# Attention: the output projection of a head pair as one step over 512 tokens in one turn, instead of two steps of 256 tokens in two turns

## What was changed

`project(n, half)` becomes `project(n)`. The table of turns that have a projection changes with it. Pairs 0 to 6 had one half in turn 3 of the next round and the other in turn 1 of the round after that; the whole pair is now in turn 3. Rounds 12 to 14 had a half in every turn; they now have a whole pair in turns 0 and 2. Pair 14 had its halves in turns 2 and 3 of the last round; the whole is now in turn 2.

```diff
--- before.py
+++ after.py
@@ -149,12 +149,10 @@
 
 
 
-PROJECT_AT = {divmod((n + 1) * ROUND_TURNS + PROJECT_TURN + 2 * half, ROUND_TURNS): (n, half)
-              for n in range(PAIRS - 1) for half in range(2)}
-for piece in range(12):
-    PROJECT_AT[divmod((PAIRS + 4) * ROUND_TURNS + piece, ROUND_TURNS)] = (PAIRS + piece // 2, piece % 2)
-for half in range(2):
-    PROJECT_AT[ROUNDS - 1, ROUND_TURNS - 2 + half] = (ROUNDS - 2, half)
+PROJECT_AT = {divmod((n + 1) * ROUND_TURNS + PROJECT_TURN, ROUND_TURNS): n for n in range(PAIRS - 1)}
+for later in range(6):
+    PROJECT_AT[divmod((PAIRS + 4) * ROUND_TURNS + 2 * later, ROUND_TURNS)] = PAIRS + later
+PROJECT_AT[ROUNDS - 1, ROUND_TURNS - 2] = ROUNDS - 2
 
 
 LAST_PAIR_AT, LAST_PAIR_COPY_AT = (PAIRS, PROJECT_TURN), (PAIRS, 2)
@@ -772,7 +770,7 @@
                 pe.wait_ge(inverted, k + 2)
                 use(n, 2 * i + 1, r_l[:, (k + 1) % L_SLOTS, L_HEADS])
 
-            def project(n, half):
+            def project(n):
 
                 u, hp = divmod(n, PAIRS)
                 if n == 0:
@@ -780,18 +778,15 @@
                     pe.wait_ge(wo_loaded, 16 * len(wo_loads))
 
                 pe.wait_ge(gq_ready, n + 1)
-                if hp == 0 and u > 0 and half == 0:
+                if hp == 0 and u > 0:
 
                     pe.wait_ge(x_added, u)
                     pe.wait_ge(f.ex_ready, u)
-                tok = slice(half * BLK // 2, (half + 1) * BLK // 2)
                 for a in range(2):
                     cols = slice(a * D // 2, (a + 1) * D // 2)
-                    last = nc.tensor.matmul(ps_y[cols, tok], wo[:, hp, cols], gq[:, n % GQ_SLOTS, tok],
-                                            start=(hp == 0 and half == 0), stop=hp == PAIRS - 2,
-                                            skip_group_check=True)
-                if half == 1:
-                    last.then_inc(projected, 1)
+                    last = nc.tensor.matmul(ps_y[cols, :], wo[:, hp, cols], gq[:, n % GQ_SLOTS, :],
+                                            start=hp == 0, stop=hp == PAIRS - 2, skip_group_check=True)
+                last.then_inc(projected, 1)
 
             def project_last(u):
 
@@ -813,7 +808,7 @@
                     use_m(k - LAG)
                     use_l(k - LAG)
                 if k >= 0 and k < len(TURNS) and TURNS[k] in PROJECT_AT:
-                    project(*PROJECT_AT[TURNS[k]])
+                    project(PROJECT_AT[TURNS[k]])
                 if -1 <= k < len(TURNS) - 1:
                     l_score(k + 1)
                 if k + M_AHEAD < len(TURNS):
```

## What the kernel has to compute

```python
x = x + attn_a(layernorm(x))     # 16 heads of 8, out = (rot_q rot_k^T / (q k^T)) v, then @ w_out + b_out
x = x + ffn(layernorm(x))        # 16 routed experts and a shared one
x = x + attn_b(layernorm(x))     # linear attention
x = x + ffn(layernorm(x))        # the same weights again
```

## Baseline

| | before |
|---|---|
| time, median of 3 runs (lowest to highest) | 322.17 us (321.65 to 324.0) |
| profiled execution, span of the slowest core | 322.8 us |
| PE (TensorE matmul) busy | 288.6 us, 89% |
| ACT (ScalarE) busy | 237.5 us, 74% |
| DVE (VectorE) busy | 230.7 us, 71% |
| POOL (GpSimd) busy | 122.9 us, 38% |
| `project`, L790 PE MATMUL 128x256 x112 | 16.9 us busy, 379 ns mean of one |
| ACT waiting for `l_score`: L841 | 2.0 us idle before, releaser PE ps_l L726 |
| PE waiting for `rotate`: L758 | 7.8 us idle before, 7.7 of it released by DVE gq L897 |

### One profiled run, no edit

One profiled execution on the slowest core, in us unless ns is written; L12 is line 12 of the kernel. 1 busy time (PEld: TensorE's weight loads), 2 busy tenths in 40 slices (PEclk: granted clock), 3 DMA queues, 4 the chain that ended last, 5 costly groups with the idle time before them and its releaser, 6 DMA issues. The chain is left out here.

```text
span 322.8 us, 4541 instructions; the slowest of 8 cores (315.3 to 322.8 us)
## 1 busy us (share of the span) xinstructions
PE 288.6 (89%) x1467; PEld 124.3 (39%) x1467; DVE 230.7 (71%) x538; ACT 237.5 (74%) x313; POOL 122.9 (38%) x119
## 2 busy tenths in 40 slices
PE   7498349999999999999799999999999999889995
PEld 2244012222222222242223333323454998554465
DVE  4864834777777677778887888986579578855843
ACT  2743574999999999999999999997578204511950
POOL 0150660666666668444444444444235103000000
PEclk9986577999999999999999999999999999999999
DMA  6675549886430000000011001100000000000001
GB/s 140 152 185 129 162 92 240 261 200 196 90 63 2 31 35 32 1 35 32 0 34 35 27 8 32 36 1 0 0 2 0 0 3 0 0 2 0 2 2 32
DMA packets 17786, 18.51 MB, mean 57 GB/s; under 512 B 2401, under 2 KB 14178, under 8 KB 17762
## 3 DMA queue, kind: packets, MB, share of 16 engines
q1 hardware_dynamic: 17762, 18.21, 21.2%
HBM read 13.23 MB, written 4.98 MB: 56 GB/s over the span
## 5 line engine op out<-in xcount | busy, mean ns | idle before, releaser
L699 POOL TENSOR_TENSOR r_m<-r_m,r_l 128x512 f32<-128x512 f32 x64 | 81.9, 1280 | 87.1 <-ACT r_l L856 87.1
L856 ACT ACTIVATE r_l<-r_l 128x1536 f32<-128x1536 f32 (+2 forms) x65 | 98.6, 1519 | 0.0
L758 PE MATMUL ps_g<-r_m,kv 128*64 128x512 f32 x256 | 70.8, 630 | 7.8 <-DVE gq L897 7.7
L841 ACT ACTIVATE r_l<-ps_l 128x1024 f32<-128x1024 f32 x64 | 68.7, 1073 | 2.0 <-PE ps_l L726 2.0
L927 DVE TENSOR_TENSOR r_m<-r_l,ps_first 128x512 f32<-128x512 f32 x64 | 44.0, 687 | 33.7 <-ACT r_l L856 33.3
L758 PE MATMUL ps_g<-r_l,kv 128*64 128x512 f32 x256 | 67.2, 601 | 0.0
L847 ACT ACTIVATE r_l<-r_l 128x512 f32<-128x512 f32 x64 | 43.7, 683 | 11.6 <-DVE r_l L887 11.6
L879 DVE COPY r_m<-ps_second 128x512 f32<-128x512 f32 x64 | 43.8, 685 | 7.4 <-PE ps_second L726 7.3
L887 DVE TENSOR_TENSOR r_l<-r_m,ps_first 128x512 f32<-128x512 f32 x64 | 43.9, 686 | 2.0
L758 PEld LDWEIGHTS ps_g<-r_l,kv 128*64 128x64 f32 x256 | 19.1, 140 | 37.6 <-issue 25.8
L726 PE MATMUL ps_first<-qk_st 64*128 64x512 bf16 x64 | 25.2, 394 | 8.3 <-DMA qk_st<-qk_scr 4.9
(11 more groups left out here) (172 smaller groups left out, 309.9 us busy)
## 6 DMA issues: line engine op xcount, KB each, us to landing
rq_rep<-rq_scr SPq DMA_DIRECT2D x16, 256.0 KB, 3.2
qk_st<-qk_scr SPq DMA_DIRECT2D x3, 512.0 KB, 8.3
qk_scr<-parts SPq DMA_DIRECT2D x2, 672.0 KB, 4.1
qk_st<-qk_scr SPq DMA_DIRECT2D x1, 1024.0 KB, 7.3
qk_st<-qk_scr SPq DMA_DIRECT2D x6, 128.0 KB, 3.2
qk_st<-qk_scr SPq DMA_DIRECT2D x3, 256.0 KB, 4.2
qk_scr<-parts SPq DMA_DIRECT2D x2, 384.0 KB, 9.7
qk_scr<-parts SPq DMA_DIRECT2D x3, 224.0 KB, 4.9
```

Source lines behind the costliest of these rows:

```text
L699: nc.gpsimd.tensor_tensor(r, r, product[:, k % L_SLOTS, :], ALU.mult).then_inc(first_inverted, 1)
L758: last = nc.tensor.matmul(ps_g[a * KV:(a + 1) * KV, :], kv[:, hp, a, j, :], r[:, a, :], start=j == 0, stop=j == SEQ_TILES - 1)
L841: nc.scalar.activation(r_l[:, (k + 1) % L_SLOTS, L_HEADS], ps_l[:], ACT.Ln).then_inc(l_logs, 1)
L856: nc.scalar.activation(r, r, ACT.Exp, scale=-1.0).then_inc(inverted, 1)
```

## Forecast, written ahead of the run

ScalarE's logarithms, 2.80 us apart, were taken to set the pace, with TensorE nearly as full. Early rounds' 0 plus late stalls' 0.3 gave 0.3 us, for 322.4 us, between 321.2 and 323.8 us.

## On the chip

Run time went up by 0.89%.

The kernel with the change took 324.94 us (median of 20 runs), the kernel before 322.61 us (median of 20 runs beside them); the ratio is 1.0089, with a 95% interval of 1.0059 to 1.012. That is 1.9 to 3.9 us more. The ratio compares undisturbed runs, and its cut at 1.5% above a kernel's fastest run falls at 323.5 us for the kernel before and at 326.8 us for the changed one, so it leaves out more of the first; the two medians over all runs stand at 1.0072.

The account below looks back on a forecast made before the run.

Parts of the forecast that it names:

- TensorE's sum is 0: On TensorE, the turn getting a whole pair grows by 0.43 us, the turn losing a half shrinks by 0.43 us.
- The stall is paid once or twice: Rounds 12 to 14: ScalarE waits 0.2 to 0.5 us once or twice, then its later turns restore the margin.
- The way to slower that I named: TensorE never regains a merged turn's cost: 0.24 us in all fourteen, 3.4 us, 325.6 us; slower by over 1%: 0.07.
- Which turn is short: First merged turn of rounds 12 to 14: 0.19 us margin against 0.43 us added, so ScalarE stands 0.24 us.
- The early rounds cost nothing: Rounds 1 to 7: turn 3's score still ends 0.35 us before ScalarE wants it, so these rounds give 0.

## Looking back

### Why the prediction was wrong

The forecast was 322.4 us, no change, from 321.2 to 323.8; it measured 324.94 us, with a ratio of 1.0089 (1.0059 to 1.012).

**The main cause.** `gq` is VectorE's product that closes a round, and TensorE's turn 2 can begin only when it is made. In rounds 13 to 15, where the score behind turn 2 had only 0.22 to 0.26 us to spare, a whole pair in turn 2 stands right behind TensorE's wait for it. The turn before it no longer has a half, but the time freed there is spent in that wait (3.5 us for 2.5 over the last rounds), so nothing of it reaches the whole pair. In rounds 13 and 14 the wait also ends 0.26 and 0.12 us later against ScalarE's logarithms, since the whole pair in turn 0 makes late the sums that VectorE needs for `gq`. The score behind the whole pair is late and ScalarE, which sets the pace, stands: the step to turn 3 takes 3.27 us for 2.80 in round 13, 3.27 for 2.91 in round 14 and 3.03 for 2.80 in round 15. Rounds 13 and 14 and the last three turns are 0.49, 0.46 and 0.23 us longer, 1.2 us in all. With only the late pairs whole the rounds took the same 168.2 us, with only the early pairs whole 167.0 us as before, and with the same whole steps moved to turns 1 and 3, 167.0 us. In round 12 the same whole pairs lost nothing, as the score had 0.55 us to spare there.

**TensorE's sum is 0: wrong, and the step that failed.** I added 0.43 us to the turn that gets the whole pair and took 0.43 us from the turn that loses a half. The sizes are right: from the projection's first matmul to the score there were 0.54 us before (118.99 to 119.53) and 0.96 us after (106.96 to 107.92). But a turn that gets shorter pays only if the engine may begin the next one earlier, and turn 2 begins when VectorE has made `gq`. The sum also put at nothing what turn 0's whole pair does to `gq`: in round 13 turn 2 began 0.26 us later against ScalarE's logarithm. Where turn 0 alone had a whole pair and turn 2 a half, the step to turn 3 of round 13 took 2.85 us; where turn 2 alone had one, in round 15, 3.03; with both, 3.27.

**The stall is paid once or twice, since ScalarE's turns then lie later: wrong.** VectorE makes `gq` behind ScalarE's results. When ScalarE slips, `gq` and with it TensorE's turn 2 slip too: in round 14, with ScalarE already 0.5 us behind, turn 2 still began 0.11 us after its logarithm, where it was 0.01 us ahead of it before. So no margin is built up, and each round pays again. The way to slower that I named, the same 0.24 us in all fourteen merged turns, had the repetition right and its place and size wrong: only three turns paid much, with 0.47, 0.36 and 0.23 us, and a fourth 0.06.

**Which turn is short.** I put the first stall in the first merged turn of rounds 12 to 14, from a margin of 0.19 us read in turn 0 of round 14. In the kernel after, turn 0's score ended 0.65 us ahead of its use in round 12, 0.05 in round 13 and 0.04 in round 14. ScalarE begins 0.04 us behind a score that it waited for, so the last two were at the limit, and only round 14 lost something there: 0.06 us in place of my 0.24, as TensorE came from a turn with no projection and no wait stands between. When that turn had a half in it, turn 0 of round 14 did stall for 0.46 us, and its round lost 0.61 us. The margins of turn 2, 0.26 and 0.22 us in rounds 13 and 14, I hadn't read.

**The early rounds cost nothing: right.** I expected the score to be 0.35 us ahead of its use; it was 0.39 us ahead, and rounds 1 to 12 took the same to 0.02 us.

**The size of the whole.** The time came out 2.5 us above the forecast. The rounds account for 0.9 us of that, 1.2 where I had 0.3 (and 322.17 + 0.3 is 322.5, not 322.4). The comparison of times gives 1.9 to 3.9 us over the kernel before; what exceeds 1.2 isn't shown to be the change's, and its cause stays open. The stretch up to round 1 took between 44 and 54 us on the cores of the kernels that were profiled, and in the two profiled executions, before and after, it was 53.5 and 52.7 us on the slowest core. The span of a run's middle core is less at the mercy of that stretch: averaged over the runs that the ratios use it was 317.1 us before, 317.0 us with only the early pairs whole (three runs), 318.0 us with only the late ones, 317.2 us with the late ones one turn later and 319.4 us with the projection between the scores, and 317.7 us with the whole change, which was timed apart from them, each with a standard error of 0.2 to 0.6 us. These differences agree roughly with the rounds. My range of 321.2 to 323.8 us also was too narrow for a time that is the worst of eight such stretches: the kernel before, timed in 20 runs, itself went from 318.7 to 325.2 us in 17 of them, with three far above.

**Were fewer and larger matmuls worth something?** The Trainium skill, in "Perfetto Trace Analysis", section "Optimizing Tensor Performance", says that larger matmuls are more efficient than smaller ones where they are possible. This case's trace shows no such gain: from a turn's second sums to its score TensorE took 0.96 us without a projection, 1.40 us with a half and 1.82 us with a whole pair in round 13, so a half adds 0.44 us and a whole pair 0.86. The weight loads of the projection were halved, from 112 to 56 on a core, but they lay beside the matmuls. The same page, in "Identifying Performance Opportunities", advises to find the gaps on the engine that one wants to make faster, and what ends each; the trace agrees that this finds the cause, since busy shares moved by a point while one gap of 0.37 us ahead of ScalarE's logarithm names it.

### What to carry to other kernels

Before moving work from one turn to another on an engine that works in order, look for a wait between the two places. Time freed ahead of a wait that another engine sets is lost, and work put behind it delays what follows wherever the next result has less to spare than the work takes, once in every such round if that other engine follows the one you made late. Look also at what the wait itself needs: work put ahead of it can make it end later. If a step is to be whole, put it behind the results that the wait needs and ahead of the wait, where the engine would stand anyway, and read the margin of the result that comes next in the very turn where it will stand.

### What the runs showed of the hardware

The rounds of one kernel repeat to 0.1 us between cores (167.01 to 167.10 us on eight cores before), and two other kernels whose whole pairs cost nothing in the rounds came to 167.0 us too, while the stretch ahead of them differs by 8 us between cores of one execution, with a granted clock of 0.63 on one core and 0.84 on another. A second stretch that differs lies behind the rounds: it took 102.2 us on most cores and 103.4 to 103.6 on those with a granted clock of 0.91 from 275 to 295 us, four before and one after. A change of 0.4% in the rounds is plain in the traces, where 20 timed runs leave 1.0059 to 1.012 for the whole.
